# A mixture-of-experts stage whose 176 inner units are contracted as 128 and 48 instead of 88 and 88

### What is the reference?

```python
DIM, INTER, E, TOPK = 256, 176, 16, 4
weights = jnp.take_along_axis(scores, topi, axis=1)              # topi: the 4 experts of a token
combine = jnp.zeros((T, E), xt.dtype).at[jnp.arange(T)[:, None], topi].add(weights)
h = jax.nn.silu(jnp.einsum('td,eid->eti', xt, W1)) * jnp.einsum('td,eid->eti', xt, W3)
expert_out = jnp.einsum('eti,edi->etd', h, W2)
y = jnp.einsum('etd,te->td', expert_out, combine)
z = jax.nn.silu(xt @ Ws1.T) * (xt @ Ws3.T) @ Ws2.T
return y + z
```

### Which lines change?

The 176 hidden units of a tile are transposed and contracted as 128 and 48. The 48 of an even tile sit on partitions 0 to 47, those of an odd tile on partitions 64 to 111, and the two small matmuls are issued one behind the other, into two PSUM banks, in the step after the odd tile. The second-layer weights lie in SBUF as a block of 128 rows and a block of 48 rows; the 48 rows that an odd tile needs are loaded from DRAM to partitions 64 to 111 with each odd tile. TensorE reads the expert's number of the next tile behind the up product instead of at the head of the step, and at the start of a turn of its loop of 8 tiles it reads three. VectorE writes the result three tiles late instead of one, as the first thing in its step. Loops of SyncE, GpSimd and VectorE are unrolled by 8 tiles in place of 4, with rings of 8 and 4 for the destinations and the weights of the router.

```diff
+        w2_main = sb("w2_main", [P, EXPERTS * DIM])
+        w2_rest = sb("w2_rest", [P, EXPERTS * DIM])
+        w2_odd = w2_rest[P // 2:P // 2 + REST, 0:RING * DIM].rearrange("p (s d) -> p s d", s=RING)
...
+        down_bank = (ps_a, ps_b)
...
+        rest_at = (0, P // 2)
...
                 sp.dma_start(row_in[:, k], sorted_dram[bass.ds(start, P), :]).then_inc(row_loaded[k], 16)
+                if c % 2 == 1:
+                    e = nc.sync.value_load(eid[0:1, bass.ds(n, 1)], min_val=0, max_val=EXPERTS - 1)
+                    sp.dma_start(w2_odd[:, c // 2], a["w2"][P - HALF:HALF, 1, bass.ds(e * DIM, DIM)]).then_inc(row_loaded[k], 16)
...
             def hidden_transposed(n, c):
                 pe.wait_ge(S["ex_hidden"], n + 1)
                 free(pe, S["ex_h_t_sb"], n)
-                for j in range(2):
-                    last = nc.tensor.transpose(ps_c[0:HALF, j * P:(j + 1) * P],
-                                               hidden[:, c % 2, j * HALF:(j + 1) * HALF], ident[:])
-                last.then_inc(S["ex_h_t_mm"], 1)
+                at = rest_at[c % 2]
+                nc.tensor.transpose(ps_c[:, 0:P], hidden[:, c % 2, 0:P], ident[:])
+                nc.tensor.transpose(ps_c[0:at + REST, P:2 * P], hidden[:, c % 2, P - at:INTER], ident[:])\
+                    .then_inc(S["ex_h_t_mm"], 1)
...
-                e = None
-                if i is None or i < PAIR_TILES:
-                    e = expert_of(n)
...
+                if i is None or i < PAIR_TILES - 1:
+                    experts[c + 1] = expert_of(n + 1)
                 if i is None or i >= 1:
-                    if e_before is None:
-                        e_before = expert_of(n - 1)
                     pe.wait_ge(S["ex_h_t_sb"], n)
-                    free(pe, S["ex_down_sb"], n - 1)
-                    for j in range(2):
-                        last = mm(ps_a[:, 0:DIM], hidden_t[0:HALF, (c - 1) % 2, j], w2[:, j, bass.ds(e_before * DIM, DIM)],
-                                  start=(j == 0), stop=(j == 1))
-                    last.then_inc(S["ex_down_mm"], 1)
-                return e
+                    free(pe, S["ex_down_sb"], n - 2)
+                    mm(down_bank[(c - 1) % 2][:, 0:DIM], hidden_t[:, (c - 1) % 2, 0], w2_main[:, bass.ds(experts[c - 1] * DIM, DIM)],
+                       start=True, stop=False)
+                    if c % 2 == 0:
+                        pe.wait_ge(row_loaded[(c - 1) % RING], 2 * (turn_of(turn, c - 1) + 1) * 16)
+                        for k, rest in enumerate((w2_rest[0:REST, bass.ds(experts[c - 2] * DIM, DIM)], w2_odd[:, (c - 1) // 2 % RING])):
+                            at = rest_at[k]
+                            mm(down_bank[k][:, 0:DIM], hidden_t[at:at + REST, k, 1], rest,
+                               start=False, stop=True).then_inc(S["ex_down_mm"], 1)
...
+            OUT_LAG = 3
+            def expert_step(turn, c, i):
+                n = turn * EX_UNROLL + c
+                if i is None or i >= OUT_LAG:
+                    expert_out(n - OUT_LAG, c - OUT_LAG, turn)
+                if i is None or 1 <= i <= PAIR_TILES:
+                    hidden_out(n - 1, c - 1)
+                if i is None or i < PAIR_TILES:
+                    expert_rows(n, c, turn)
+                if i is None or i < PAIR_TILES:
+                    gate("ex", n, c, INTER, INTER)
```

More of the change, by code:

```diff
@@ L55 @@
 SUM_ZERO_COLS = 1056
+EX_UNROLL = 2 * RING
+REST = INTER - P
 FINAL_ROWS = (4,) * 7 + (2, 2)
@@ L147, in decoder @@
         w13 = sb("w13", [P, KC, EXPERTS * SHARED])
-        w2 = sb("w2", [HALF, 2, EXPERTS * DIM])
+        w2_main = sb("w2_main", [P, EXPERTS * DIM])
+        w2_rest = sb("w2_rest", [P, EXPERTS * DIM])
+        w2_odd = w2_rest[P // 2:P // 2 + REST, 0:RING * DIM].rearrange("p (s d) -> p s d", s=RING)
         ws13 = sb("ws13", [P, KC, 2 * SHARED])
@@ L241, in decoder @@
         hit = sb("hit", [P, TOPK])
-        hit_gate = sb("hit_gate", [P, 2])
-        sum_row = sb("sum_row", [P, RING], U32)
+        hit_gate = sb("hit_gate", [P, RING])
+        sum_row = sb("sum_row", [P, EX_UNROLL], U32)
         spare_row_i = sb("spare_row_i", [P, 1], I32)
@@ L251, in decoder @@
         fin_shift = sb("fin_shift", [P, 2, 4])
-        EX_UNROLL = 2 * RING
         flat_k = k_blk[:, 0].rearrange("p k h m -> p (k h m)")
@@ L347, in pair_at, with loads @@
             return 4 * k + 2 * r + within
+        def loads(c):
+            return 1 + c % 2
         FIN_LOADS = PAIR_TILES // RING
@@ L401, in emit @@
                 elif i == 5:
-                    sp.dma_start(w2[:], a["w2"]).then_inc(S["experts_in"], 16)
+                    sp.dma_start(w2_main[0:HALF], a["w2"][:, 0]).then_inc(S["experts_in"], 16)
+                    sp.dma_start(w2_main[HALF:P], a["w2"][0:P - HALF, 1]).then_inc(S["experts_in"], 16)
+                    sp.dma_start(w2_rest[0:REST], a["w2"][P - HALF:HALF, 1]).then_inc(S["experts_in"], 16)
                 elif i == 1:
@@ L438, in expert_rows @@
             def expert_rows(turn, c):
-                n, k, t = turn * RING + c, c % RING, turn + c // RING
+                n, k = turn * EX_UNROLL + c, c % RING
                 free(sp, S["ex_t_mm"], n - 3)
@@ L448, in _ @@
             sp.wait_ge(S["tails_in"], 16 * (EXPERTS - FIRST_TAILS))
-            with sp.Fori(1, PAIR_TILES // RING) as turn:
-                for c in range(RING):
+            for i in range(RING, EX_UNROLL):
+                expert_rows(0, i)
+            with sp.Fori(1, PAIR_TILES // EX_UNROLL) as turn:
+                for c in range(EX_UNROLL):
                     expert_rows(turn, c)
@@ L681, in transpose_rows @@
             def transpose_rows(n, c, turn):
-                pe.wait_ge(row_loaded[c % RING], (turn + 1) * 16)
+                pe.wait_ge(row_loaded[c % RING], loads(c) * (turn + 1) * 16)
                 free(pe, S["ex_t_sb"], n)
@@ L691, in hidden_transposed, with turn_of, expert_step @@
                 free(pe, S["ex_h_t_sb"], n)
-                for j in range(2):
-                    last = nc.tensor.transpose(ps_c[0:HALF, j * P:(j + 1) * P],
-                                               hidden[:, c % 2, j * HALF:(j + 1) * HALF], ident[:])
-                last.then_inc(S["ex_h_t_mm"], 1)
+                at = rest_at[c % 2]
+                nc.tensor.transpose(ps_c[:, 0:P], hidden[:, c % 2, 0:P], ident[:])
+                nc.tensor.transpose(ps_c[0:at + REST, P:2 * P], hidden[:, c % 2, P - at:INTER], ident[:])\
+                    .then_inc(S["ex_h_t_mm"], 1)
             def expert_of(n):
                 return nc.tensor.value_load(eid[0:1, bass.ds(n, 1)], min_val=0, max_val=EXPERTS - 1)
-            def expert_step(turn, c, i, e_before):
+            def turn_of(turn, c):
+                return turn + c // RING
+            def expert_step(turn, c, i, experts):
                 n = turn * RING + c
-                e = None
-                if i is None or i < PAIR_TILES:
-                    e = expert_of(n)
                 if i is None or i < PAIR_TILES - 1:
@@ L710, in expert_step @@
                 if i is None or i < PAIR_TILES:
+                    e = experts[c]
                     pe.wait_ge(S["ex_t_sb"], n + 1)
@@ L731, in _ @@
             pe.wait_ge(S["pos_ready"], TILES)
-            pe.wait_ge(S["experts_in"], 48)
+            pe.wait_ge(S["experts_in"], 80)
             pe.wait_ge(S["eid_ready"], 1)
@@ L735, in _, with experts_around @@
             transpose_rows(0, 0, 0)
-            e = None
+            def experts_around(n, c):
+                return {c + k: expert_of(n + k) for k in (-2, -1, 0)}
+            experts = {0: expert_of(0)}
             for i in range(EX_UNROLL):
-                e = expert_step(0, i, i, e)
+                expert_step(0, i, i, experts)
             with pe.Fori(1, PAIR_TILES // EX_UNROLL - 1) as turn:
-                e = None
+                experts = experts_around(turn * EX_UNROLL, 0)
                 for c in range(EX_UNROLL):
-                    e = expert_step(turn * (EX_UNROLL // RING), c, None, e)
-            e = None
+                    expert_step(turn * (EX_UNROLL // RING), c, None, experts)
+            experts = experts_around(PAIR_TILES - EX_UNROLL, PAIR_TILES - EX_UNROLL)
             for i in range(PAIR_TILES - EX_UNROLL, PAIR_TILES + 1):
-                e = expert_step(0, i, i, e)
+                expert_step(0, i, i, experts)
         @block.scalar
@@ L1022, in results @@
             def results(turn, c, first):
-                n, k = turn * RING + c, c % RING
+                n, k = turn * EX_UNROLL + c, c % RING
                 alone(pool, S["ex_dest"], n + 1, S["pool_waited"])
@@ L1027, in results @@
                 if c >= SUMS or not first:
-                    alone(pool, ex_stored[(c - SUMS) % RING], (turn + (c - SUMS) // RING + 1) * 16, S["pool_waited"])
```

(39 more changed lines are left out.)

### What does the profiler show before the change?

The page is one execution under the profiler, slowest core; times in us unless marked ns, Lnnn a source line. Parts: engine busy times, 40 slices in busy tenths (PEclk is TensorE's granted clock), DMA queues, the critical chain, the costliest instruction groups (busy, mean ns, idle before and its releaser), DMA issues. The chain is left out here.

```text
span 1107.6 us, 26250 instructions
## 1 busy us (share of the span) xinstructions
PE 926.6 (84%) x6554; PEld 710.1 (64%) x6585; DVE 776.1 (70%) x2809; ACT 535.4 (48%) x1313; POOL 669.3 (60%) x794
## 2 busy tenths in 40 slices
PE   3599938989988989899999772999999999999910
PEld 1367727767777767677777661777777777777700
DVE  5568749988979889889899741555566555555654
ACT  0357637767767767677777530222222222222214
POOL 4656727776758766768776331566666666666643
PEclk9779969989989989999999865999999999999965
DMA  3042732121111111112133113566666666666677
GB/s 110 25 163 80 215 101 78 62 64 54 63 54 57 59 53 64 59 59 63 54 131 150 41 50 128 93 107 106 106 104 104 106 107 106 102 105 107 97 211 263
DMA packets 84582, 106.86 MB, mean 96 GB/s; under 512 B 10215, under 2 KB 74314, under 8 KB 84171
## 3 DMA queue, kind: packets, MB, share of 16 engines
q1 hardware_dynamic: 56339, 65.60, 19.6%
q0 software_dynamic: 26880, 36.32, 18.5%
q10 hardware_dynamic: 1296, 4.19, 0.9%
HBM read 52.57 MB, written 53.51 MB: 96 GB/s over the span
## 5 line engine op out<-in xcount | busy, mean ns | idle before, releaser
L1029 POOL DMA_INDIRECT sum_rows<-prod,sum_row x144 | 223.4, 1551 | 165.1 <-DVE sum_row L1466 121.0
L977 POOL TENSOR_TENSOR prod<-qk 128x256 f32<-128x256 f32 (+3 forms) x128 | 192.6, 1538 | 17.4 <-ACT qk L753 15.9
L985 POOL DMA_INDIRECT sorted_rows<-x,pos x128 | 129.6, 1013 | 59.5 <-issue 36.3
L724 PE MATMUL ps_a<-w,c_prob_t 88*128 x576 | 148.2, 379 | 0.7 <-DVE c_prob_t L1458 0.7
L724 PEld LDWEIGHTS ps_a<-w,c_prob_t 88*128 88x128 f32 x576 | 108.9, 189 | 39.4 <-issue 10.1
L753 ACT ACTIVATE k_blk<-ps_kv 128x256 f32<-128x256 f32 x144 | 55.3, 384 | 137.8 <-PE ps_kv L685 137.8
L1154 DVE TENSOR_REDUCE ps_qkv<-prod 128x16 f32<-128x256 f32 (+3 forms) x128 | 98.8, 818 | 22.4 <-POOL prod L977 11.4
L715 PE MATMUL ps_qkv<-w,k_blk 128*128 x288 | 98.3, 464 | 0.0
L715 PE MATMUL ps_score<-w,k_blk 128*128 x288 | 97.9, 462 | 0.0
L779 ACT ACTIVATE k_blk<-ps_kv,k_bias_blk,k_scale_blk 128x128 f32<-128x128 f32 x256 | 95.7, 456 | 0.1
L1475 DVE TENSOR_SCALAR prod<-ps_a,hit_gate 128x256 f32<-128x256 f32 x144 | 69.7, 484 | 32.7 <-PE ps_a L724 31.3
(11 more groups left out here) (227 smaller groups left out, 2192.9 us busy)
## 6 DMA issues: line engine op xcount, KB each, us to landing
k_blk<-sorted_rows SPq DMA_DIRECT2D x144, 133.0 KB, 2.1
w<-in_w SPq DMA_DIRECT2D x3, 2816.0 KB
w<-sum_rows SPq DMA_DIRECT2D x14, 512.0 KB, 6.6
sum_rows<-zeros SPq DMA_DIRECT2D x8, 528.0 KB, 5.1
xt_in<-in_x_t SPq DMA_DIRECT2D x32, 128.0 KB, 2.5
ctx_in<-in_ctx_t SPq DMA_DIRECT2D x32, 128.0 KB, 2.6
x_in<-in_x SPq DMA_DIRECT2D x32, 128.0 KB, 2.3
sum_rows<-base SPq DMA_DIRECT2D x32, 128.0 KB, 2.2
```

Source lines behind the costliest of these rows:

```text
L724: last = mm(ps_a[:, 0:DIM], hidden_t[0:HALF, (c - 1) % 2, j], w2[:, j, bass.ds(e_before * DIM, DIM)], start=(j == 0), stop=(j == 1))
L977: last = g.tensor_tensor(products(t, r), q[:, 4 * r:4 * r + 4].unsqueeze(2).broadcast_to(shape), k[:, 0:m].unsqueeze(1).broadcast_to(shape ...
L985: g.indirect_dma_start(out=sorted_dram, out_offset=bass.IndirectOffsetOnAxis(ap=pos[:, t.ring, j:j + 1], axis=0), in_=x2[:, t.ring], in_of ...
L1029: g.indirect_dma_start(out=sum_dram[c % SUMS], out_offset=bass.IndirectOffsetOnAxis(ap=sum_row[:, k:k + 1], axis=0), in_=down[:, k], in_of ...
```

### What were the times without the change?

| | before |
|---|---|
| median of 3 runs | 1107.85 us (1105.01 to 1112.6) |
| profiled execution, its own time | 1109.36 us |
| its span | 1107.6 us |
| mean granted clock of TensorE | 0.923 |
| TensorE matmul busy | 926.6 us (84%) |
| VectorE busy | 776.1 us (70%) |
| ScalarE busy | 535.4 us (48%) |
| GpSimd busy | 669.3 us (60%) |

### What was expected?

TensorE, busy 99.62 of 100 us, sets the expert stage's pace, with the gate's chain as floor: 3 us less over 144 tiles, perhaps 2 us from earlier expert numbers, about as much lost to the last stores; 1104 us, between 1086 and 1122.

### What happened to the run time?

The kernel now needs 4.5% more time.

The changed kernel takes 1157.62 us (median of 4 runs, 1156.11 to 1158.46) where the kernel before takes 1108.53 us: 1.045 times as long (95% interval 1.041 to 1.048), 49 us slower. The span of the profiled execution is 1156.2 us for 1107.6 us.

What follows compares the result with a forecast made beforehand.

Steps and rivals of the forecast that it cites:

- 72 odd steps, each 0.03 us shorter: Expert stage: odd steps put at 2.46 us, even ones at 2.49 us as now, 3 us less over 144 tiles.
- Earlier expert numbers may give 2 us: TensorE's reads of expert numbers in the expert stage: made earlier, they may save 2 us.
- The two 48s of a pair take 0.43 us if they overlap, and an even step stays at 2.49 us: Expert stage's down product: 0.43 us for each tile's 128 units, 0.43 us for both 48s; even steps lose no TensorE work.
- sixteen small products in a row: Attention stage: sixteen records of 256 columns on 64-row pieces through in 1.09 us, taken as evidence that the 48s overlap.
- The gate's chain as a floor: Expert stage: up product, silu, gate, hidden transposes allow no step much below 2.46 us; TensorE's saved 0.43 us becomes waiting.
- The slower side named: Expert stage: 48s do not overlap, 72 even steps take 0.43 us more, 31 us; slower by over 1% had chance 0.23.
- What was put off the path: VectorE's new order and the extra 48 KB loads: claimed to lie off the path, no size given.
- the two stores that come free together: Kernel's end: the last two stores cost about as much as the 2 us that earlier expert numbers may give.

### Why was the prediction wrong?

The prediction was 1104 us, no change; the kernel takes 1157.62 us, 49 us more. The main cause is the reading of expert numbers at the head of a turn of TensorE's loop, three in a row: two more such reads in the kernel before cost 27 us by themselves. The longer pairs of tiles add about 20 us. The sum had a slip as well, too small to matter: 72 odd steps, each 0.03 us shorter, are 2 us and not the 3 us that it has.

- **Earlier expert numbers may give 2 us: this step failed.** It priced a read within a step and put nothing for the head of the loop's turn, where the change reads three numbers because a register's value of the turn before is not at hand. Ahead of the head lies only the 128-unit product of an odd step, 0.43 us, where there had been 0.86 us. TensorE then stands idle for about 1.90 us, 17 times, while its sequencer goes through the three reads, which start 0.74 to 0.79 us apart. With two unused reads added to the old kernel's turns, and nothing else changed, the step over a turn grew from 2.69 to 4.23 us, 0.77 us a read, and the kernel took 1133.52 us, 27 us more. In the changed kernel the granted clock fell behind the idle time, and the step behind the turn grew, at 5 of the 17 turns; at one of them the up product took 1.93 us instead of 1.19 us. That adds about 8 us: the step behind the turn's takes 3.30 us on average, 2.84 us where the clock holds.

- **The two 48s of a pair take 0.43 us if they overlap, and an even step stays at 2.49 us: this step failed too.** The even step is the one that contracts the 48s of both tiles. Counted from up product to up product it measured 2.87 us, 0.38 us more. Its down product, one product of 128 rows and two of 48 rows, takes 1.16 us and not 0.86 us, and the row transposes behind it 0.28 us and not 0.22 us. The two 48s start within 0.01 us of each other, as forecast, but the weight loads ahead of and behind them wait 0.33 us each, and their two passes are 0.32 us apart. With both contracted over all 128 rows, one behind the other, the three take 1.29 us and none of them waits: side by side saved 0.13 us there and 0.08 us of a pair, not 0.43 us. The Trainium skill says in "TensorEngine Tiling (Array Packing)", section "Tiling Modes", that a change of the tiling mode drains TensorE. The two waits of 0.33 us, which are there with the 48 rows and not with 128, agree with it. The Trainium skill says in "TensorE: Matmul & The Clock Gate", section "Part 3: Packing small matmuls — row/col tiling", that matmuls on different row groups start some 4 ns apart. The rows here show 0.01 us or less, so on that the trace agrees as far as they can tell. The prediction took the overlap from sixteen small products in a row, 3.4 us of streams in 1.09 us, which is more than two at a time and where a switch is shared by sixteen, and applied it to two.

- **The gate's chain as a floor: right.** The prediction had the wait for the gate eat what TensorE saves, with no step below about 2.46 us. Counted from up product to up product, the step that saves work measured 2.40 us. With the 48s left out most steps wait for their gate and take 2.43 us. Counted from row transposes to row transposes, as the prediction counts, the two steps of a pair read 2.11 and 3.16 us, because the wait stands between the row transposes and the hidden transposes of the even step, 0.51 us and not 0.22 us. So a pair is 2.40 and 2.87 us, 5.27 us, for 4.98 us before: the floor takes back most of the 0.43 us that the odd step saves, and the switch adds 0.38 us to the even step. With the reads moved out of the head of the turn a pair was still 5.27 us; with silu left out of that kernel as well, the wait vanishes and a pair is 4.91 us, 2.05 us and, with the switch as before, 2.86 us.

- **The slower side named, 1135 us with the 48s one behind the other: not what happened.** They overlap. A time near it, 1137.59 us, came when two of the three reads were moved from the head of the turn to behind the first up product, but from the switch, which makes a pair 0.29 us longer, and from what the reads still cost, 0.88 us a turn.

- **What was put off the path stayed there, as far as the trace shows.** In the expert stage TensorE waited neither for the extra 48 KB loads nor, beyond the gate, for VectorE. The end of the kernel behind the last row transposes is 2.0 us longer, which is about what the two stores that come free together were given. VectorE's new order was not tried alone.

Reads (27 us, as measured in the kernel before) and pairs (about 70 times 0.29 us, 20 us) make 47 of the 49 us. What the reads cost in the changed kernel itself is somewhat more, about 32 us with the slow clock, and the untouched stage ahead happened to be 6 us shorter in the execution compared.

### What carries over to other kernels?

A value that is reused across steps is free only inside one turn of a loop: look at what the head of a turn must read again, and how much queued matmul work covers it. Price small matmuls on a part of the array's rows with the switch in and out, from a place where as few stand in a row as will stand in the new kernel. When an engine's work in a step is cut, check first how long the chain through the other engines is that ends in the next step; with 48 of 176 units left out altogether, an ordinary pair of tiles of this kernel took 4.86 us, only 0.12 us less than with all of them before the change.

### What did the runs show of the hardware that was not expected?

- A read of a number into a TensorE register took about 0.77 us where nothing covered it (2.69 to 4.23 us for two), of which the load itself was 0.30 us. One read inside an ordinary step, behind the up product's 1.19 us, left no gap; two there left a gap of 0.39 us ahead of the down product, and of 0.65 and 0.70 us when the 48s were left out or contracted over all 128 rows.
- The granted clock can fall after a gap of 1.90 us: at 5 of 17 turns in the changed kernel, with much the same gap at each, the granted clock of the 4.5 us behind it was 0.62 to 0.65, for the most part at the lower of the two levels (1.2 and 2.4 GHz), and at the others 1.00. With two reads added to the old kernel, gaps of about 1.57 us, and one of 2.01 us, left it at 1.00 from 700 to 1000 us, so the length of the gap alone does not decide it.
- Two products of 48 rows, side by side between products of 128 rows, saved 0.13 us of the 0.43 us that one of them streams (1.16 us for the three, 1.29 us one behind the other).
